# Audio tower on eight cores: new step orders for four engines, with the same steps

**Profile.** How to read it: one execution, slowest core, us unless ns; L and a number is a source line. 1 busy time by engine, 2 the same in 40 slices (tenths; PEclk the granted TensorE clock), 3 DMA queues, 4 the chain that set the end, 5 groups by cost and what they waited for, 6 DMA issues and landing times.

```text
span 368.3 us, 5320 instructions; the slowest of 8 cores (365.0 to 368.3 us)
## 1 busy us (share of the span) xinstructions
PE 318.6 (86%) x1964; PEld 258.9 (70%) x1964; DVE 223.1 (61%) x637; ACT 185.2 (50%) x385; POOL 83.2 (23%) x106
## 2 busy tenths in 40 slices
...
DMA packets 3330, 7.57 MB, mean 21 GB/s; under 512 B 428, under 2 KB 2408, under 8 KB 3048
## 3 DMA queue, kind: packets, MB, share of 16 engines
...
HBM read 6.48 MB, written 0.75 MB: 20 GB/s over the span
## 4 chain that ended last, share of the span: by engine, by line
PE 50%; DVE 19%; issue 13%; ACT 8%; POOL 5%; DMA 2%; SPq 1%; DVEq 0%; POOLq 0%; ACTq 0%
PE P L740 5%; PE PC L991 5%; DVE KZ L1332 4%; DVE MX L1348 4%; PE P L865 3%; PE P L679 3%; PE P L991 3%; PE P L888 3%; PE P L680 3%; PE P L681 3%; PE P L750 3%; DVE HC L1437 2%; DMA WS<-in_split_w 2%; PE P L904 2%; PE P L809 2%
## 5 line engine op out<-in xcount | busy, mean ns | idle before, releaser
L1348 DVE TENSOR_REDUCE MX<-P 124x1 f32<-124x367 f32 x96 | 44.9, 530 | 4.3 <-PE P L865 4.1
L1110 ACT ACTIVATE ET<-P 124x372 f32<-124x372 f32 (+1 forms) x96 | 40.7, 492 | 13.3 <-PE P L904 11.7
L1139 ACT ACTIVATE G<-PC,C 128x372 f32<-128x372 f32 x48 | 27.1, 576 | 28.4 <-PE PC L681 27.9
L865 PE MATMUL P<-KZ,Q 128*124 128x372 f32 x96 | 33.8, 419 | 5.2 <-DVE V L1339 4.5
L991 PE MATMUL PC<-W,G 128*124 128x128 f32 x288 | 37.3, 274 | 0.9 <-ACT G L1139 0.9
L991 PEld LDWEIGHTS PC<-W,G 128*124 128x124 f32 x288 | 35.4, 186 | 1.8 <-ACT G L1139 1.2
L904 PE MATMUL P<-Q,KZ 128*124 128x372 f32 (+1 forms) x96 | 33.3, 397 | 2.5 <-ACT ET L1110 1.9
L589 POOL TENSOR_TENSOR smA<-smA,EXPO 124x3 f32<-124x3 f32 (+1 forms) x12 | 12.1, 1011 | 89.6 <-DVE smA L1256 62.0
L589 POOL TENSOR_TENSOR smB<-smB,EXPO 124x3 f32<-124x3 f32 x8 | 7.4, 929 | 108.0 <-DVE smB L1168 108.0
L865 PEld LDWEIGHTS P<-KZ,Q 128*124 128x124 f32 x96 | 19.8, 213 | 12.7 <-DVE MX L1348 6.0
L1090 ACT ACTIVATE QKR<-P,C 128x372 fp32r<-128x372 f32 x32 | 18.9, 590 | 17.5 <-PE P L681 14.1
...
## 6 DMA issues: line engine op xcount, KB each, us to landing
...
```

The source lines that it names most:

```text
L865: pe.matmul(l.P[0:TP, (1 + u) % 3, 0:NT], chunk(l.Q[:, h // 2, :], c), l.KZ[:, h, :], start=True, stop=True).then_inc(l.s1_mm.sem, 1)
L1110: s.activation(l.ET[0:rows, h % ET_HEADS, k, :], l.P[0:rows, st_bank(i), 0:NT], ACT.Exp, scale=FACTOR).then_inc(l.exp1.sem, 1)
L1139: s.activation(k.G1[:, t % 4, :], k.PC[:, bank, 0:NT], ACT.Gelu, bias=col("b1", t))\
L1348: v.tensor_reduce(l.MX[:, u // CH, u % CH:u % CH + 1], l.P[0:TP, (1 + u) % 3, 0:L], AX.X, ALU.max)\
```

**Old kernel.**

| what | value |
|---|---|
| median of 3 runs (lowest, highest) | 369.58 us (367.91, 369.83) |
| the profiled execution's own time | 370.14 us |
| its span on the slowest core (all cores) | 368.3 us (365.0 to 368.3) |
| PE busy | 318.6 us, 86% |
| DVE busy | 223.1 us, 61% |
| ACT busy | 185.2 us, 50% |
| POOL busy | 83.2 us, 23% |

**Reference program.**

```python
h = relu(tanh(conv9(x) * scale) + bias)            # scale: 1 / norm of the 9-tap window, at most 1
h = h + attention(layernorm(h))                     # relu MLPs for embedding, key and query; one head, softmax over 367
h = h + expert_ffn(layernorm(h))                    # layernorm, 128x128 + residual, 512-wide gelu MLP, 128x128, gelu
h = h + attention8(layernorm(h))                    # 8 heads of 16, softmax over 367, output projection
h = h + top2_of_8_experts(layernorm(h))             # all 8 experts (256 wide, gelu) computed, two of them weighted in
```

**Change tried.** The four lists are replaced. No step is added or taken out, no wait changes, and each stream's steps stay in their own order; only the interleaving of the streams on each engine differs. The GpSimd list, the whole first part of TensorE's and VectorE's, and TensorE's list around the first pair of eight-head attentions are shown; the rest of TensorE's and VectorE's and all of ScalarE's are cut.

```diff
 ORDER = {
     "gpsimd": """
-        b0.presets a0.window a0.root a1.window a1.root a0.rstd1 b1.presets a1.rstd1 a0.split_fc1 b0.split_qk
-        c0.split_w1 a0.rstd2 a1.rstd2 b0.rstd1 b0.qk0 b1.rstd1 b0.qk1 b0.qk2 b0.qk3 b1.qk0 b1.qk1 b1.qk2
+        b1.presets b0.presets a0.window a0.root a1.window a0.rstd1 a1.root a1.rstd1 b0.split_qk c0.split_w1
+        a0.split_fc1 a0.rstd2 a1.rstd2 b0.rstd1 b1.rstd1 b0.qk0 b0.qk1 b1.qk0 b0.qk2 b0.qk3 b1.qk1 b1.qk2
         b1.qk3 b0.rstd2 a2.window a2.root a2.rstd1 b1.rstd2 a3.window a3.root a3.rstd1 a2.rstd2 a3.rstd2
-        b2.rstd1 b2.qk0 b3.rstd1 b2.qk1 b2.qk2 b2.qk3 b3.qk0 b3.qk1 b3.qk2 b3.qk3 b2.rstd2 b3.rstd2
+        b2.rstd1 b2.qk0 b2.qk1 b2.qk2 b2.qk3 b3.rstd1 b3.qk0 b3.qk1 b3.qk2 b3.qk3 b2.rstd2 b3.rstd2
     """.split(),
     "tensor": """
         a0.window a0.conv a0.conv/1 a0.conv/2 a1.window a1.conv a1.conv/1 a1.conv/2 a0.turn1 a0.hid0
         a0.hid0/e a0.hid1 a0.hid1/e a0.hid2 a0.hid2/e a0.hid3 a0.hid3/e a0.queries a0.queries/1 a0.queries/2
-        a0.queries/3 a0.keys a0.keys/1 a0.keys/2 a0.keys/3 a0.emb a0.emb/1 a0.emb/2 a1.turn1 a0.scores
-        a1.hid0 a1.hid0/e a1.hid1 a1.hid1/e a1.hid2 a1.hid2/e a1.hid3 a1.hid3/e a1.queries a1.queries/1
-        a1.queries/2 a1.queries/3 a0.probsT a1.keys a1.keys/1 a0.attend a0.attend/1 a0.attend/2 a1.keys/2
-        a1.keys/3 a1.emb a1.emb/1 a1.emb/2 a1.scores a0.turn2 a1.probsT a0.attn a1.attend a1.attend/1
+        a1.turn1 a0.queries/3 a0.keys a0.keys/1 a0.keys/2 a0.keys/3 a0.emb a0.emb/1 a0.emb/2 a1.hid0
+        a1.hid0/e a1.hid1 a1.hid1/e a1.hid2 a1.hid2/e a1.hid3 a0.scores a1.hid3/e a1.queries a1.queries/1
+        a1.queries/2 a1.queries/3 a1.keys a1.keys/1 a0.probsT a1.keys/2 a1.keys/3 a0.attend a0.attend/1
+        a0.attend/2 a1.emb a1.emb/1 a1.emb/2 a1.scores a0.turn2 a1.probsT a0.attn a1.attend a1.attend/1
         a1.attend/2 a0.fc1_0 a0.fc1_1 a0.fc1_2 a0.fc1_3 a0.fc2 a0.fc2/1 a0.fc2/2 a0.fc2/3 a1.turn2 a0.last
         a1.attn a1.fc1_0 a1.fc1_1 a1.fc1_2 a1.fc1_3 a1.fc2 a1.fc2/1 a1.fc2/2 a1.fc2/3 b0.turn1 a1.last
-        b0.qk0 b0.qk0/k b0.qk1 b0.qk1/k b0.qk2 b0.qk2/k b0.qk3 b0.qk3/k b0.values b1.turn1 b0.s0 b0.s0/1
...
-        b0.qk0 b0.qk0/k b0.qk1 b0.qk1/k b0.qk2 b0.qk2/k b0.qk3 b0.qk3/k b0.values b1.turn1 b0.s0 b0.s0/1
-        b0.s1 b0.s1/1 b0.s2 b0.s2/1 b0.s3 b0.s3/1 b0.s4 b0.s4/1 b0.s5 b0.s5/1 b0.s6 b0.s6/1 b1.qk0 b0.s7
-        b0.s7/1 b0.s8 b1.qk0/k b0.s8/1 b0.s9 b1.qk1 b0.s9/1 b0.s10 b1.qk1/k b0.s10/1 b1.qk2 b1.qk2/k b0.s11
-        b0.s11/1 b1.qk3 b1.qk3/k b1.values b0.maxT b1.s0 b1.s0/1 b0.st0 b0.st0/1 b0.st0/2 b1.s1 b1.s1/1
-        b0.st1 b1.s2 b0.st1/1 b1.s2/1 b0.st1/2 b1.s3 b0.st2 b0.st2/1 b1.s3/1 b0.st2/2 b1.s4 b0.st3 b1.s4/1
-        b0.st3/1 b1.s5 b0.st3/2 b0.st4 b1.s5/1 b0.st4/1 b1.s6 b0.st4/2 b1.s6/1 b1.s7 b1.s7/1 b0.av0 b0.av0/1
-        b0.av0/2 b0.st5 b0.st5/1 b1.s8 b1.s8/1 b1.s9 b0.st5/2 b1.s9/1 b0.st6 b1.s10 b0.st6/1 b1.s10/1
-        b0.st6/2 b1.s11 b0.st7 b1.s11/1 b0.st7/1 b0.st7/2 b1.maxT b0.av1 b0.av1/1 b0.av1/2 b0.ctx b1.st0
-        b1.st0/1 b1.st0/2 b1.st1 b1.st1/1 b0.ctxT b1.st1/2 b1.st2 b1.st2/1 b0.proj b1.st2/2 b1.st3 b1.st3/1
-        b1.st3/2 b1.st4 b1.st4/1 b1.st4/2 b1.av0 b1.av0/1 b1.av0/2 a2.window a2.conv b1.st5 b1.st5/1
...
+        b0.qk0 b0.qk0/k b0.qk1 b0.qk1/k b0.qk2 b0.qk2/k b1.turn1 b0.qk3 b0.qk3/k b0.values b0.s0 b1.qk0
+        b0.s0/1 b0.s1 b0.s1/1 b0.s2 b0.s2/1 b0.s3 b0.s3/1 b0.s4 b0.s4/1 b0.s5 b0.s5/1 b1.qk0/k b0.s6 b0.s6/1
+        b0.s7 b0.s7/1 b0.s8 b0.s8/1 b1.qk1 b0.s9 b0.s9/1 b0.s10 b0.s10/1 b1.qk1/k b0.s11 b0.s11/1 b1.qk2
+        b1.qk2/k b1.qk3 b1.qk3/k b0.maxT b0.st0 b1.values b1.s0 b1.s0/1 b0.st0/1 b0.st0/2 b0.st1 b0.st1/1
+        b0.st1/2 b0.st2 b0.st2/1 b1.s1 b1.s1/1 b0.st2/2 b0.st3 b1.s2 b1.s2/1 b0.st3/1 b1.s3 b0.st3/2 b1.s3/1
+        b0.st4 b0.st4/1 b0.st4/2 b1.s4 b1.s4/1 b1.s5 b0.av0 b0.av0/1 b0.av0/2 b1.s5/1 b0.st5 b1.s6 b0.st5/1
+        b1.s6/1 b1.s7 b0.st5/2 b0.st6 b1.s7/1 b1.s8 b0.st6/1 b0.st6/2 b1.s8/1 b1.s9 b1.s9/1 b0.st7 b0.st7/1
+        b1.s10 b0.st7/2 b1.s10/1 b1.s11 b1.s11/1 b0.av1 b0.av1/1 b0.av1/2 b1.maxT b0.ctx b0.ctxT b1.st0
+        b1.st0/1 b1.st0/2 b0.proj b1.st1 b1.st1/1 b1.st1/2 b1.st2 b1.st2/1 b1.st2/2 b1.st3 b1.st3/1 b1.st3/2
...
     "vector": """
-        a0.squares a0.window a0.clamp a0.split_hid a0.norm1 a1.window a0.scale1 a1.clamp a0.turn1 a1.norm1
-        a1.scale1 a0.queries a0.keys a0.emb a0.scores a1.turn1 a0.scores/1 a0.scores/2 a1.queries a0.probsT
+        a0.squares a0.window a0.clamp a0.split_hid a0.norm1 a0.scale1 a1.window a1.clamp a0.turn1 a1.norm1
+        a1.scale1 a0.queries a0.keys a1.turn1 a0.emb a0.scores a0.scores/1 a0.scores/2 a0.probsT a1.queries
         a0.recip a0.attend a0.moments2 a1.keys a1.emb a1.scores a1.scores/1 a1.scores/2 a0.scale2 a0.scale3
-        a1.probsT a1.recip a0.attn a1.attend a1.moments2 a1.scale2 a1.scale3 a0.fc2 a0.last a1.attn
-        a0.result b0.norm1 b0.scale1 a1.fc2 b0.bias a1.last b0.turn1 a1.result b1.norm1 b0.qk0 b0.qk1
-        b1.scale1 b0.qk2 b1.bias b0.qk3 b0.values b0.s0 b0.s0/1 b0.s1 b0.s1/1 b0.s2 b0.s2/1 b0.s3 b0.s3/1
-        b0.s4 b0.s4/1 b0.s5 b1.turn1 b0.s5/1 b0.s6 b0.s6/1 b0.s7 b0.s7/1 b0.s8 b0.s8/1 b0.s9 b0.s9/1 b0.s10
-        b0.s10/1 b1.qk0 b0.s11 b0.s11/1 b1.qk1 b0.maxT b1.qk2 b0.maxT/0 b0.maxT/1 b0.maxT/2 b0.maxT/3 b1.qk3
+        a1.probsT a1.recip a0.attn a1.attend a1.moments2 a1.scale2 a1.scale3 a0.fc2 a1.attn a0.last
+        a0.result b0.norm1 b0.scale1 a1.fc2 b0.bias a1.last b0.turn1 a1.result b1.norm1 b1.scale1 b1.bias
+        b0.qk0 b0.qk1 b0.qk2 b1.turn1 b0.qk3 b0.values b0.s0 b0.s0/1 b0.s1 b0.s1/1 b0.s2 b0.s2/1 b0.s3
+        b0.s3/1 b0.s4 b0.s4/1 b0.s5 b0.s5/1 b0.s6 b0.s6/1 b0.s7 b0.s7/1 b0.s8 b0.s8/1 b0.s9 b1.qk0 b0.s9/1
+        b0.s10 b0.s10/1 b1.qk1 b0.s11 b0.s11/1 b0.maxT b0.maxT/0 b0.maxT/1 b0.maxT/2 b0.maxT/3 b1.qk2 b1.qk3
         b1.values b1.s0 b1.s0/1 b1.s1 b1.s1/1 b1.s2 b1.s2/1 b1.s3 b1.s3/1 b1.s4 b1.s4/1 b1.s5 b1.s5/1 b1.s6
         b1.s6/1 b1.s7 b1.s7/1 b1.s8 b1.s8/1 b1.s9 b1.s9/1 b1.s10 b1.s10/1 b1.s11 b1.s11/1 b1.maxT b1.maxT/0
         b1.maxT/1 b1.maxT/2 b1.maxT/3 b0.ctx b0.proj b0.norm2 b0.scale2 a2.window a2.clamp a2.norm1
-        c0.router c0.x_low c0.top2 c0.rank c0.combT a2.scale1 b1.ctx c0.bias a2.turn1 b1.proj c0.e0 b1.norm2
-        b1.scale2 a3.window a3.clamp a3.norm1 a2.queries c0.e1 a2.keys a3.scale1 a2.emb a2.scores a3.turn1
-        a2.scores/1 c0.e2 a2.scores/2 a3.queries a3.keys a2.probsT a2.recip a3.emb a3.scores a3.scores/1
-        a3.scores/2 a2.attend a2.moments2 c0.e3 a3.probsT a3.recip a2.scale2 c0.e4 a2.scale3 a3.attend
-        a3.moments2 c0.e5 a2.attn c0.e6 a3.scale2 a3.scale3 a2.fc2 c0.e7 a2.last a3.attn c1.router c1.x_low
-        a2.result b2.norm1 c1.top2 c1.rank c1.combT b2.scale1 a3.fc2 b2.bias c1.bias a3.last b2.turn1
...```

The steps of GpSimd that are named first here are these:

```python
yield "b.presets"      # of the first batch of each lane
g.memset(l.KZ[:, :, :].bitcast(F32), 0.0).then_inc(l.presets.sem, 1)
g.memset(l.V[:, :, :, HD + 1:32], 0.0)
g.memset(l.V[:, :, :, HD:HD + 1], 1.0)
g.memset(l.M[:, :, :, :], 0.0).then_inc(l.presets.sem, 1)
...
yield "a.rstd1"
power(l.smA[:, 0, :], l.smA[:, 1, :], 0, l.dveA, l.dveA.at(n, RSTD1_IN), l.powA)
```

More of the change, by code:

```diff
@@ L110 @@
-        b0.av0/2 b0.st5 b0.st5/1 b1.s8 b1.s8/1 b1.s9 b0.st5/2 b1.s9/1 b0.st6 b1.s10 b0.st6/1 b1.s10/1
-        b0.st6/2 b1.s11 b0.st7 b1.s11/1 b0.st7/1 b0.st7/2 b1.maxT b0.av1 b0.av1/1 b0.av1/2 b0.ctx b1.st0
-        b1.st0/1 b1.st0/2 b1.st1 b1.st1/1 b0.ctxT b1.st1/2 b1.st2 b1.st2/1 b0.proj b1.st2/2 b1.st3 b1.st3/1
-        b1.st3/2 b1.st4 b1.st4/1 b1.st4/2 b1.av0 b1.av0/1 b1.av0/2 a2.window a2.conv b1.st5 b1.st5/1
-        a2.conv/1 a2.conv/2 c0.turn2 b1.st5/2 b1.st6 c0.router b1.st6/1 b1.st6/2 b1.st7 b1.st7/1 b1.st7/2
@@ L115 @@
[L115 to L144, removed]
@@ L145 @@
-        c3.e4/2 c3.q4 c2.e6/2 c2.q6 c3.p5 c3.e5 c3.e5/1 c3.e5/2 c3.q5 c2.e7 c2.e7/1 c3.p6 c3.e6 c3.e6/1
-        c3.e6/2 c3.q6 c2.e7/2 c3.e7 c3.e7/1 c3.e7/2
+        b0.qk0 b0.qk0/k b0.qk1 b0.qk1/k b0.qk2 b0.qk2/k b1.turn1 b0.qk3 b0.qk3/k b0.values b0.s0 b1.qk0
+        b0.s0/1 b0.s1 b0.s1/1 b0.s2 b0.s2/1 b0.s3 b0.s3/1 b0.s4 b0.s4/1 b0.s5 b0.s5/1 b1.qk0/k b0.s6 b0.s6/1
+        b0.s7 b0.s7/1 b0.s8 b0.s8/1 b1.qk1 b0.s9 b0.s9/1 b0.s10 b0.s10/1 b1.qk1/k b0.s11 b0.s11/1 b1.qk2
+        b1.qk2/k b1.qk3 b1.qk3/k b0.maxT b0.st0 b1.values b1.s0 b1.s0/1 b0.st0/1 b0.st0/2 b0.st1 b0.st1/1
@@ new lines @@
+        b1.st4 b1.st4/1 b1.st4/2 b1.av0 b1.av0/1 b1.av0/2 b1.st5 b1.st5/1 a2.window a2.conv a2.conv/1
+        b1.st5/2 b1.st6 a2.conv/2 c0.turn2 b1.st6/1 b1.st6/2 b1.st7 c0.router b1.st7/1 b1.st7/2 b1.av1
+        c0.first b1.av1/1 b1.av1/2 c0.combT b1.ctx c0.bias c0.p0 a2.turn1 b1.ctxT c0.e0 c0.e0/1 c0.e0/2
+        b1.proj c0.q0 a2.hid0 a2.hid0/e a2.hid1 a2.hid1/e a2.hid2 c0.p1 a2.hid2/e a2.hid3 a2.hid3/e c0.e1
+        c0.e1/1 c0.e1/2 a2.queries c0.q1 a3.window a3.conv a3.conv/1 a3.conv/2 a2.queries/1 a2.queries/2
@@ new lines @@
```

(60 more changed lines are left out.)

22 lines of the change are left out of this document (14 added, 8 removed).

**Predicted.** TensorE was taken to set the pace where it has work, so gains lie in its gaps. The terms gave 369.6 - 4.5 - 1 = 364.1 us; the stated prediction was 364.3 us, between 359.5 and 370.

**Outcome.** The edit saved 3.0% of the run time.

The kernel takes 358.38 us (median of 4 runs, 357.66 to 359.21) where the one before takes 368.99 us (4 runs beside it): a ratio of 0.970, with a 95% interval of 0.968 to 0.972. That is 10.6 us less; the prediction had 5.3 us less and a lower bound of 359.5 us. On that scale the whole change is 11.1 us, and a step of 0.001 is 0.37 us.

What follows compares the result with a forecast made beforehand.

Steps and rivals of the forecast that it cites:

- The start: Before the first transposes: VectorE's scalings 0.86 instead of 4.59 us, starting about one root earlier; 4.5 us together.
- The clock behind the start: TensorE at 20 to 30 us: a shorter wait may save 1 to 3 us of slow matmuls, counted as 1.
- the first attention pair: VectorE is the limit there; its order changes but its work stays, so nothing was counted.
- new gaps and closed ones should cancel: Later stretches: TensorE stays nearly full, so new and closed gaps cancel; no term in the sum.
- The way to a slower kernel: Lane 1's normalisation before the first key step: waits of some 3 us per attention pair, clock drop, 373 us; slower 0.12.

Runs made afterwards that it cites:

- the three moves at the start alone: Kernel before with both clearings first, first block's reciprocal root ahead of second's window root, its scalings ahead of second's window sums: ratio 0.986, 5.1 us less.
- the clearing alone: Kernel before with one move: lane 1's clearing on GpSimd first of all, not behind the first block's reciprocal root: ratio 0.989, 4.1 us less.
- the new part a alone: New orders as far as the end of part a of batches 0 and 1, the kernel before's from there on: ratio 0.987, 5.0 us less.

**Why the prediction was wrong in size.**

The change made the kernel 10.6 us faster (ratio 0.970), about twice the forecast. (The forecast's terms add up to 364.1 us; its last line says 364.3 us.) **The main cause has two parts of about equal size: the start, 5.1 us, and the first pair of eight-head attentions, 4.8 us; the stretches behind them net 1.3 us.** Kernels that follow the new lists only as far as some stage show it: with the three moves at the start alone the ratio to the kernel before is 0.986, with the new lists up to the first pair 0.987, through it 0.973, through batches 2 and 3's first parts 0.979, and whole 0.970. (Against undisturbed runs of the kernel before, 369.5 us, these are 5.1, 5.0, 9.8, 7.8 and 11.1 us.)

- **The start was right, in mechanism and about in size.** The forecast was 4.5 us from VectorE's three scalings, freed of GpSimd's clearing and of one root, and 1 us from the clock. Those moves alone measured 5.1 us (3.4 to 6.9 us by the interval); the clearing alone measured 4.1 us (3.6 to 4.7), and with it the scalings fell from 4.59 to 0.86 us. The scalings' rows in the two traces (one tile, duration ns min/median/max), before and after, show how far a single one was stretched:

```profile
L1207 DVE TENSOR_SCALAR NA<-HA,mvA,smA x12: 329/342/4278, 21.3 to 186.8; 124x128 f32<-124x128 f32 x12
```

```profile
L1206 DVE TENSOR_SCALAR NA<-HA,mvA,smA x12: 336/341/2426, 20.7 to 176.2; 124x128 f32<-124x128 f32 x12
```

  Before, the first of the three stood for 4.28 us and the second, started 0.26 us behind it, for 4.08 us; both ended when GpSimd's last clearing had ended, and the third took 0.33 us. (The 2.43 us after is the second block's, which now stands beside GpSimd's splits.) The Trainium skill, page "SBUF — State Buffer", section "Who interferes with whom", says that VectorE's scalar forms in their two-port mode and GpSimd's instructions lock each other out of a shared pair of SBUF ports; the trace agrees in that the scalings stood until the clearings ended, 4.28 for 0.34 us, while no run here shows in which mode they ran.

- **The clock behind the start came as forecast in direction; its size is only bounded.** With the clearing alone the first transposes come 3.9 us earlier and batch 0's attention (the step that writes its values) 5.2 us earlier; with all three moves it is 4.6 and 5.2 us (means over the cores). So 0.6 to 1.3 us were gained on the way, where 1 us was forecast, in a stretch in which TensorE spent less time at 1.2 GHz (13.2 us before, 6.4 and 7.1 us in these two kernels, worked out from the granted clock up to the first key instruction). That the clock gave all of it was not isolated.

- **The step that failed is the first attention pair: "its order changes, but its work stays, so I count nothing".** It brought 4.8 us. VectorE is the limit there, as the prediction said: from the first key instruction to batch 0's last score maximum it was busy 24.4 of 25.5 us with the old order of this pair and 20.0 of 21.2 us with the new one (means over the cores; some normalisation steps moved ahead of the stretch). But the work did not stay: the instructions were the same, not their durations. With this pair's order new, the 16 instructions with which VectorE writes the two batches' keys took 10.7 us instead of 13.4 us, as only three of them instead of eight were stretched beside GpSimd's query passes. That is 2.7 us; batch 0's maxima came 2.6 us earlier than with the new part a alone. A wait of 1.48 us of TensorE for GpSimd's window sums of batch 2 went as well, since batch 0's projection, which those sums wait for, now comes earlier. The two add up to 4.2 of the 4.8 us.

  That GpSimd's passes stretch the key instructions was shown by one move: with GpSimd's last two query passes of batch 0 put back beside them, four of them took 0.92 us instead of 0.61 us, and everything up to batch 0's projection came 1.0 us later than in the whole change. That this also sets the end was not shown: the delay was gone at the window sums of batch 2, and that kernel's ratio is 0.971 where the whole change's is 0.970. A rival for part of the 4.8 us stays open: in the same stretch (80 to 130 us) TensorE's mean granted clock rose from 0.83 to 0.93 on the profiled cores. So the cause inside the pair is argued from the traces, and only its sum, 4.8 us, is measured. The same section of the Trainium skill's page "SBUF — State Buffer" says that a VectorE instruction with two SBUF inputs contends with a GpSimd instruction that reads SBUF; the trace agrees beside GpSimd's additions, 0.92 for 0.61 us in the mean.

- **That "new gaps and closed ones should cancel" behind the first pair was nearly right, by luck.** The next stretch lost 2.0 us (ratio 0.973 to 0.979), and the second attention pair with the last expert parts gained 3.3 us (0.979 to 0.970). Why that stretch loses was not isolated. The times of the steps in the traces do not place the loss either: the two profiled executions stand 0.7 us apart already at batch 0's projection, up to where both kernels have the same order, and the new order names the window of batch 2 two steps later.

- **The way to a slower kernel did not come.** It was feared that batch 1's normalisation, set ahead of the first key step, would hold up the ring of projection buffers and open waits of some 3 us in each attention pair, for 373 us. That normalisation does take 1.90 us in the whole change where it took 1.67 us, and the longest wait of TensorE for the ring grew from 1.8 to 2.7 us (3.2 us in all instead of 2.2 us). Yet batch 0's values came earlier, at 93.01 us instead of 100.20 us on the profiled cores.
